# Four-layer graph network on 2,048 nodes: memsets, casts and order of work in the first layer's front

**Profile.** The page is one execution under the profiler, slowest core; times in us unless marked ns, Lnnn a source line. Parts: engine busy times, 40 slices in busy tenths (PEclk is TensorE's granted clock), DMA queues, the critical chain, the costliest instruction groups (busy, mean ns, idle before and its releaser), DMA issues.

```text
span 534.5 us, 6141 instructions
## 1 busy us (share of the span) xinstructions
PE 453.5 (85%) x2324; PEld 211.9 (40%) x2324; DVE 373.2 (70%) x579; ACT 276.6 (52%) x328; POOL 162.1 (30%) x106
## 2 busy tenths in 40 slices
PE   6786799999999999825988898786649599999997
PEld 1331222233333335402555666563336313222597
DVE  6678776331101006678999999998999998578575
ACT  2484775603333112378777777725786284655310
POOL 5353563510000002146888988840000000000000
PEclk9877999999999999966999999999897789999999
DMA  8993000000000000000000000000000000000001
GB/s 315 425 422 148 1 1 0 0 1 0 1 0 1 0 1 0 2 1 1 0 1 1 0 1 1 0 1 1 1 0 1 0 0 1 2 1 1 0 1 40
DMA packets 4171, 18.37 MB, mean 34 GB/s; under 512 B 1200, under 2 KB 1840, under 8 KB 2096
## 3 DMA queue, kind: packets, MB, share of 16 engines
q1 hardware_dynamic: 3696, 17.93, 8.2%
q10 hardware_dynamic: 448, 0.07, 0.1%
HBM read 17.47 MB, written 0.52 MB: 34 GB/s over the span
## 4 chain that ended last, share of the span: by engine, by line
PE 51%; DVE 35%; ACT 5%; issue 4%; POOL 4%; DMA 1%; ACTq 0%; DVEq 0%; POOLq 0%
PE ps L691 21%; DVE big L1415 7%; PE ps L928 4%; PE ps L801 4%; PE ps L661 3%; DVE big L1251 3%; PE ps L989 3%; DVE ps L1445 3%; DVE big L1278 2%; PE ps L651 2%; PE ps L932 2%; DVE big L1259 2%; PE ps L919 2%; DVE big L1238 2%; DVE big L1265 2%
## 5 line engine op out<-in xcount | busy, mean ns | idle before, releaser
L691 PE MATMUL ps<-big,ht 128*64 128x512 f32 x384 | 84.3, 594 | 0.0
L790 PE MATMUL ps<-big 128*128 128x512 f32 (+3 forms) x92 | 38.7, 536 | 24.2 <-DVE big L1265 24.1
L801 PE MATMUL ps<-big,feat 128*66 128x128 f32 (+3 forms) x368 | 58.1, 314 | 0.0
L1159 DVE TENSOR_TENSOR ht<-ps,st 128x512 f32<-128x512 f32 x6 | 4.2, 692 | 69.6 <-PE ps L704 69.6
L266 POOL TENSOR_TENSOR big<-big 128x1024 f32<-128x1024 f32 x16 | 43.6, 2726 | 29.4 <-ACT big L416 29.4
L508 ACT ACTIVATE big<-ps,st 128x1024 f32<-128x1024 f32 x32 | 35.5, 1114 | 30.0 <-PE ps L919 29.9
L801 PEld LDWEIGHTS ps<-big,feat 128*66 128x66 f32 x368 | 43.3, 138 | 17.9 <-issue 14.3
L1140 DVE TENSOR_REDUCE rowmax<-ps 128x1 f32<-128x1024 f32 x32 | 38.3, 1221 | 13.1 <-PE ps L651 12.6
L691 PEld LDWEIGHTS ps<-big,ht 128*64 128x64 f32 x384 | 26.9, 137 | 51.3 <-issue 51.3
L1445 DVE SCALAR_TENSOR_TENSOR ps<-big,st 128x1024 f32<-128x1024 f32 x32 | 41.3, 1293 | 7.8 <-ACT big L508 7.0
L352 ACT ACTIVATE big<-ps 128x512 f32 (+1 forms) x64 | 35.2, 595 | 16.0 <-PE ps L661 10.4
(11 more groups left out here) (248 smaller groups left out, 816.0 us busy)
## 6 DMA issues: line engine op xcount, KB each, us to landing
big<-in_adj_t SPq DMA_DIRECT2D x16, 1024.0 KB, 21.3
xs<-in_x SPq DMA_DIRECT2D x2, 256.0 KB, 3.2
out<-xs SPq DMA_DIRECT2D x4, 128.0 KB, 1.8
idf<-in_ident ACTq DMA_DIRECT2D x1, 64.0 KB, 3.2
w_sb<-in_w SPq DMA_DIRECT2D x1, 32.0 KB, 19.0
bias_sb<-in_bias SPq DMA_DIRECT2D x1, 32.0 KB, 19.4
sel_sb<-in_sel ACTq DMA_DIRECT2D x1, 2.0 KB, 3.6
wkq<-in_w_k ACTq DMA_DIRECT2D x1, 2.0 KB, 7.2
```

The source lines that it names most:

```text
L691: last = nc.tensor.matmul(ps[h * D:(h + 1) * D, 6 + n % 2, :], src, attn[:, j, c * CH:(c + 1) * CH], start=(j == 0), stop=(j == T - 1))
L790: last = nc.tensor.matmul(gram_bank(c)[:, s * P:(s + k) * P], xa[:, j * P:(j + 1) * P], xt[:, i * P:(i + k) * P], start=True, stop=True)
L801: return nc.tensor.matmul(ps[0:AUG, bank, (i % TC) * P:(i % TC + k) * P], src, w, start=first, stop=True, skip_group_check=True)
```

**Old kernel.**

- median of 3 runs (range): 537.26 us (534.17 to 538.16)
- the profiled execution, time: 536.26 us
- its span in the trace: 534.5 us
- TensorE matmuls, busy: 453.5 us (85%)
- VectorE, busy: 373.2 us (70%)
- ScalarE, busy: 276.6 us (52%)
- GpSimd, busy: 162.1 us (30%)

**Reference program.**

```python
h = jnp.maximum(_layernorm(x, axis=-1), 0.0)          # x: 2048 x 64
x = x + _L0_gnn_ref(h, adj, w_k, w_q)

def _L0_gnn_ref(h, adj, w_k, w_q):
    h = h - h.mean(axis=-1, keepdims=True)
    h = h / jnp.maximum(jnp.linalg.norm(h, axis=-1, keepdims=True), 1e-12)
    k = h @ w_k                                       # 2048 x 8
    q = h @ w_q
    a_att = jax.nn.softmax(k @ q.T / jnp.sqrt(8.), axis=-1)
    a = adj.astype(jnp.float32) * a_att
    a = a / a.sum(axis=-1, keepdims=True)
    result = a; fact = 1.0
    for i in range(2, 4):
        a = a @ a
        fact = fact * i
        result = result + a / fact
    return result @ h
```

**Modification.**

- The memsets of k_part and q_part write fp32 words in place of bf16 elements (for -1.0 a word that holds it twice); the memset of ht's lower half moves from GpSimd to the start of VectorE's program.
- Tile 13 is cast on GpSimd and leaves HIDDEN, tile 7 goes to ScalarE and into HIDDEN; GpSimd casts tiles 13, 14 and 15 in two halves each; no cast is left between the exponentials of the first chunk.
- ScalarE makes idb and less between its squares, behind a semaphore of their own; the root of the second half comes between the copies of the first and the second turned group.
- TensorE runs 26 dummy matmuls at seven steps of VectorE after the first six, where there were 18 at five steps.
- TensorE issues a chunk's shift row ahead of the next row-maximum group, and waits for its copy behind that group.

```diff
@@ -5,6 +5,7 @@
 
 
 from contextlib import ExitStack
+import struct
 
 import concourse.bass as bass
 from concourse import mybir
@@ -51,11 +52,11 @@
     return b % 2 == 1 or b == NB - 1
 HALF_DONE = 1 + max(c for c, chunk in enumerate(CHUNKS) if any(j < T // 2 for j, i in chunk))
 
-CAST = {"g": (0, 2, 5, 6, 7, 14, 15), "v": (3, 4), "a": (1, 8, 9, 10, 11, 12, 13)}
-
-HIDDEN = (1, 3, 4, 8, 9, 10, 11, 12, 13)
+CAST = {"g": (0, 2, 5, 6, 13, 14, 15), "v": (3, 4), "a": (1, 7, 8, 9, 10, 11, 12)}
+
+HIDDEN = (1, 3, 4, 7, 8, 9, 10, 11, 12)
 MASKS = [(c, j) for c in range(NC) for j in range(T) if j not in HIDDEN]
-AFTER = [(c, j) for c in range(2, NC) for j in HIDDEN if c == NC - 1 or j >= T - 6]
+AFTER = [(c, j) for c in range(2, NC) for j in HIDDEN if c == NC - 1 or j >= T - 7]
 HALF = N // 2
 
 ROUNDS = [(0, 0), (1, 0), (0, 1), (1, 1)]
@@ -68,6 +69,8 @@
 N8_AHEAD = 12
 ABSENT = 2.0 ** 60
 H_MAX = 8.1
+
+TWO_ONES = struct.unpack("<f", struct.pack("<I", 0xBF80BF80))[0]
 def runs(chunk, diagonal):
 
     out = []
@@ -173,7 +176,7 @@
         w_ready wt_ready wlo_ready wup_ready sum1_done step lift_ready lift2_ready wa_ready wh_ready wh_read wh_set
         best_ready bt_ready m_ready rows_ready row1_set row2_set aggt_ready aggt_set aggt_back z_ready zm_ready pe_ready
         absent_ready far_set sum2_done elu_ready elu_exp ln5_ready h3_ready parts_ready sum3_ready sum3_read y_ready out_done
-        norm_a norm_b tanh_a tanh_b wa_set xa_late less_set wup_late mask_ready coef_x along_x diff_ready dist_ready eps_set own_read kpart_ready x_late w_late xc_ready uc_ready sq_ready first_var first_std first_feat""".split()
+        norm_a norm_b tanh_a tanh_b wa_set xa_late less_set wup_late mask_ready coef_x along_x diff_ready dist_ready eps_set own_read kpart_ready x_late w_late xc_ready uc_ready sq_ready first_var first_std first_feat c_in ht_pad""".split()
         S = {n: sem(n) for n in names}
         adj_in = [sem(f"adj_in_{j}") for j in range(T)]
 
@@ -220,30 +223,30 @@
                              xs[:, q * TC:q * TC + TC, :]).then_inc(S["out_done"], 16)
             sp.wait_ge(S["out_done"], 16 * NC)
 
-        W_IN, W_LATE = 16 * 4, 16 * 5
+        W_IN, W_LATE = 16 * 2, 16 * 5
 
 
         @block.gpsimd
         def _(pool):
-            nc.gpsimd.memset(k_part[:, :], 0.0).then_inc(S["const_set"], 1)
-            nc.gpsimd.memset(q_part[:, :], 0.0).then_inc(S["const_set"], 1)
+            nc.gpsimd.memset(k_part[:, :].bitcast(F32), 0.0).then_inc(S["const_set"], 1)
+            nc.gpsimd.memset(q_part[:, :].bitcast(F32), 0.0).then_inc(S["const_set"], 1)
             nc.gpsimd.memset(feat[:, :, D:D + 1], 1.0).then_inc(S["const_set"], 1)
             nc.gpsimd.memset(half_col[:, :], 1.0).then_inc(S["const_set"], 1)
             nc.gpsimd.memset(ones[:, :], 1.0).then_inc(S["const_set"], 1)
             pool.wait_ge(S["const_set"], 5)
-            nc.gpsimd.memset(ht[D:P, :], 0.0).then_inc(S["const_set"], 1)
             for w in (wk_rep, wq_rep, w3_sb):
                 nc.gpsimd.memset(w[D:P, :, :], 0.0).then_inc(S["const_set"], 1)
             nc.gpsimd.memset(w2_sb[D:P, :], 0.0).then_inc(S["const_set"], 1)
+            pool.wait_ge(S["const_set"], 9)
+            nc.gpsimd.memset(q_part[MROW:KM, :].bitcast(F32), TWO_ONES).then_inc(S["const_set"], 1)
             pool.wait_ge(S["const_set"], 10)
-            nc.gpsimd.memset(q_part[MROW:KM, :], -1.0).then_inc(S["const_set"], 1)
-            pool.wait_ge(S["const_set"], 11)
 
             pool.wait_ge(S["feat_ready"], 1)
             for j in CAST["g"]:
                 pool.wait_ge(adj_in[j], 16)
-                nc.gpsimd.tensor_copy(mask8[:, j, :], adj_stage[:, j, :], saturate=False)\
-                    .then_inc(S["cast_g"], 1)
+                for a in (slice(0, HALF), slice(HALF, N)) if j >= T - 3 else (slice(0, N),):
+                    last = nc.gpsimd.tensor_copy(mask8[:, j, a], adj_stage[:, j, a], saturate=False)
+                last.then_inc(S["cast_g"], 1)
 
             for c, j in MASKS:
                 pool.wait_ge(S["exp_ready"], T * c + j + 1)
@@ -301,7 +304,9 @@
                 nc.scalar.activation(mask8[:, j, :], adj_stage[:, j, :], ACT.Copy,
                                      bias=-1.0 if j in HIDDEN else 0.0, saturate=False).then_inc(S["cast_a"], 1)
 
-            for dst, src in ((idf[:, :], ident), (sel_sb[:, :], sel), (wkq[:, 0, :], w_k), (wkq[:, 1, :], w_q)):
+            for dst, src in ((idf[:, :], ident), (sel_sb[:, :], sel)):
+                act.dma_start(dst, src).then_inc(S["c_in"], 16)
+            for dst, src in ((wkq[:, 0, :], w_k), (wkq[:, 1, :], w_q)):
                 act.dma_start(dst, src).then_inc(S["w_in"], 16)
             nc.scalar.preload_act_table_set("sqrt_and_others")
 
@@ -323,19 +328,21 @@
 
             square(sq, xc, 0, "xc_ready")
             square(sq, xc, 1, "xc_ready")
+            act.wait_ge(S["c_in"], 32)
+            nc.scalar.copy(idb[:, :], idf[:, :])
+            for n in range(4):
+                last = nc.scalar.activation(less[0:KP, n, :], idf[0:KP, 0:KP], ACT.Copy, scale=sel_sb[0:KP, n:n + 1])
+            last.then_inc(S["less_set"], 1)
             square(sq_2, ur, 0, "uc_ready")
             square(sq_2, ur, 1, "uc_ready")
             root("first_var", 1, st[:, 3, 0:HT], st[:, 2, 0:HT], "first_std")
             act.wait_ge(S["w_in"], W_IN)
-            act.wait_ge(S["const_set"], 11)
+            act.wait_ge(S["const_set"], 10)
             nc.scalar.copy(wk_rep[0:D, :, :], wkq[:, 0:1, :].to_broadcast([D, 9, EMB]))
             nc.scalar.copy(wq_rep[0:D, :, :], wkq[:, 1:2, :].to_broadcast([D, 9, EMB])).then_inc(S["wa_set"], 1)
-            transposed(0, (0, 1))
-            nc.scalar.copy(idb[:, :], idf[:, :])
-            for n in range(4):
-                last = nc.scalar.activation(less[0:KP, n, :], idf[0:KP, 0:KP], ACT.Copy, scale=sel_sb[0:KP, n:n + 1])
-            last.then_inc(S["less_set"], 1)
+            transposed(0, (0,))
             root("var_ready", 1, st[:, 3, HT:T], st[:, 2, HT:T], "std_ready")
+            transposed(0, (1,))
             k_rounding(0, 0)
             transposed(0, (2, 3))
             k_rounding(1, 0)
@@ -344,7 +351,7 @@
             k_rounding(1, 1)
             k_rounding(2, 1)
             nc.scalar.preload_act_table_set("exp_and_others")
-            for j in CAST["a"][:-1]:
+            for j in CAST["a"]:
                 cast(j)
             def weights_0(c, j):
 
@@ -355,8 +362,6 @@
             act.wait_ge(S["mrow_ready"], 1)
             nc.scalar.copy(k_part[MROW:KM, 0:CH], ps[MROW:KM, 7, :]).then_inc(S["mrow_set"], 1)
             for j in range(T):
-                if j == 6:
-                    cast(CAST["a"][-1])
                 if j in CAST["g"]:
                     act.wait_ge(S["cast_g"], CAST["g"].index(j) + 1)
                 elif j in CAST["v"]:
@@ -584,7 +589,7 @@
 
             pe.wait_ge(S["const_set"], 1)
             fill(6)
-            for steps, n in ((2, 3), (4, 4), (6, 4), (9, 4), (12, 3)):
+            for steps, n in ((2, 4), (4, 4), (6, 4), (9, 4), (12, 4), (15, 3), (17, 3)):
                 pe.wait_ge(S["step"], steps)
                 fill(n)
 
@@ -611,10 +616,11 @@
                                             start=False, stop=True, skip_group_check=True)
                 last.then_inc(S[done], 1)
 
-            pe.wait_ge(S["w_in"], W_IN)
+            pe.wait_ge(S["c_in"], 32)
             pe.wait_ge(S["first_feat"], 1)
             turn_features(0)
             pe.wait_ge(S["wa_set"], 1)
+            pe.wait_ge(S["ht_pad"], 1)
             replicate(0, 0)
             replicate(1, 0)
             pe.wait_ge(S["feat_ready"], 1)
@@ -706,13 +712,8 @@
                 last.then_inc(S["t0_ready"], 1)
 
             for m in range(8 * NC + 8 + AHEAD):
-                if m < 8 * NC:
-                    group_max(m)
                 n = m - 8 - AHEAD
-                if n < 0:
-                    fill_with_parts(6, 1)
-                    continue
-                if n % 8 == 0:
+                if n >= 0 and n % 8 == 0:
                     c = n // 8
                     pe.wait_ge(S["mcol_ready"], c + 1)
                     if c:
@@ -721,7 +722,13 @@
                         last = nc.tensor.matmul(ps[MROW:KM, 7, k * P:(k + 1) * P],
                                                 m_parts[:, TC * c + k, :], idb[:, :], start=True, stop=True)
                     last.then_inc(S["mrow_ready"], 1)
-                    pe.wait_ge(S["mrow_set"], c + 1)
+                if m < 8 * NC:
+                    group_max(m)
+                if n < 0:
+                    fill_with_parts(6, 1)
+                    continue
+                if n % 8 == 0:
+                    pe.wait_ge(S["mrow_set"], n // 8 + 1)
                 group_score(n)
                 if n >= 16:
                     propagate(0, n - 16)
@@ -1109,6 +1116,7 @@
                                 ps[0:KP, 4 + 2 * h:6 + 2 * h, :])\
```

(3 more changed lines are left out.)

**After the run.** Change in run time: -1.4%.

The changed kernel takes 529.21 us (median of 4 runs, 527.38 to 531.20), the kernel before beside it 536.65 us: 7.4 us less, ratio 0.9863 (95% interval 0.9824 to 0.9901). The forecast was 529.2 us. The profiled execution took 530.87 us, its span is 529.1 us.

A forecast was written before the change was run, and what follows sets the result against it. Up to about 52 us a chain of short waits bounds the kernel, from about 77 us TensorE. 2.4 + 1.3 + 1.5 + 1.1 + 1.0 + 1.2 = 8.5 us, less 0.5, gives 8 us: 529.2 us, range 525 to 534.

The forecast's parts named there:

- the seven terms: Front and later chunks: savings of 2.4, 1.3, 1.5, 1.1, 1.0 and 1.2 us, less 0.5 us for the second copy.
- the loss of 0.5 us on the second copy: ScalarE's copy of the second turned group, put later by the root ahead of it: 0.5 us taken off the sum.
- Memsets: 2.4 us less on VectorE's chain: VectorE's two tiny scalings of means, 1.79 and 0.92 us beside GpSimd's memset, fall to about 0.17 us each: 2.4 us less.
- Shift row ahead of the next group: 1.1 us: Before the first score: shift-row matmuls and copy, issued first, overlap the wait for a row maximum's late buffer: 1.1 us less.
- Later chunks give 0.5 us twice: Chunks after the first: the shift row's earlier issue saves 0.5 us in each of two, 1.0 us in the sum.
- Reached 3.7 us earlier it should fall before GpSimd's late casts: VectorE's copy of the maxima's parts, 1.74 us, comes before GpSimd's late casts and costs 0.2 us: 1.5 us less.
- Cast out of the exponentials: 1.2 us: First chunk: ScalarE's cast of tile 13 leaves the exponentials, where the chain stood still for 1.19 us: 1.2 us less.
- Dummy matmuls: 1.3 us through the clock: TensorE's first turn and replications: fills keep the clock up, about 0.8 us in eight transposes and some 0.5 us in replications.
- The root between the copies: nothing, or 0.4 us lost: ScalarE, between turned-group copies: readies features TensorE doesn't wait for, so no gain, or 0.4 us lost on the second copy.
- That seven ScalarE casts and the late GpSimd casts would hold the exponentials back: First exponentials and masks: casts delay them, the lead is waited away, time stays 538 us; chance of within 1%: 0.21.

**Why the prediction was right in its time, and where a step of it missed.**

The kernel got 7.4 us shorter (536.65 to 529.21 us) because the chain of short waits in the first layer's front ends sooner: the first transposes after the first propagation start 7.1 and 6.2 us earlier in two traces of the changed kernel (103.64 and 104.51 us in place of 110.75). The main cause that single removals show is the memsets, about 2.7 us; the shift row's order is the second, 1.3 us at that milestone. The time, the direction and the largest single term were right. Of the seven terms, the copy of the maxima's parts and the later chunks brought less than forecast, the cast's cost was put too low and was paid back elsewhere, the dummy matmuls were worth nothing in the end, and the loss of 0.5 us on the second copy didn't occur. They balanced.

- **Memsets: 2.4 us less on VectorE's chain. Right, and the main cause.** VectorE's scaling of the first means, a 128x8 operation, took 1.79 us beside a 1.80 us memset of GpSimd and 0.17 us without; the second 0.92 and 0.17 us. From VectorE's first operation on x to the first features it is 10.80 us in place of 13.17: 2.4 us, of which 2.2 show in the start time, as x landed 0.2 us later in that trace. With the memsets put back the kernel took 532.33 us, 0.9917 of the kernel before, where the whole change has 0.9863: about 2.7 us of the 7.4. The intervals just overlap (0.9887 to 0.9947 and 0.9824 to 0.9901), but the memset change alone, on the kernel before, was also clear of no change, 0.9959 (0.9931 to 0.9986). The Trainium skill, "SBUF — State Buffer", section "Who interferes with whom", has a tensor_scalar in a two-port mode and any GpSimd instruction exclude each other for a whole instruction; the stall and its end with the memset agree. The Trainium skill, "VectorE: DVE Perf Modes", section "Zero memsets can be issued as uint32 (trn2)", has a memset cost by the element, whatever its type. GpSimd's memsets agree here: 2,048 bf16 took 1.80 us and the same bytes as 1,024 fp32 0.95 us.
- **Shift row ahead of the next group: 1.1 us. Right, 1.3 us.** With this order alone undone, and the parts of the maxima ready at the same 44.4 us, the first score came 1.38 us later and the first transposes after the propagation 1.26 us later.
- **"Later chunks give 0.5 us twice": missed.** From the second chunk's shift row to the third's went 11.75 us before and 11.67 after, and all that followed won 0.1 us. With the order undone the second chunk took 11.97 us, so 0.3 us is the most that it gave there.
- **"Reached 3.7 us earlier it should fall before GpSimd's late casts": this step failed.** It is about the copy that makes the bf16 parts of chunk 0's maxima. The change itself gave GpSimd a cast that starts when tile 13 lands, at 42.15 us (41.99 in the second trace), and the copy came at 43.60 (42.31): it took 0.60 and 0.76 us in place of 1.73, not 0.2, and in the second trace the subtraction behind it took 0.93 us in place of 0.16. The five small operations there took 1.4 and 2.3 us against 2.5 before, and 1.0 us where tile 13 stayed on ScalarE. Forecast 1.5 us less, measured 1.1 and 0.2 us. Halves of a cast bound each wait to a half, but the next operation can then wait for the other half: with the memsets put back, the halves of tile 14's cast held two operations for 0.98 and 0.97 us. The Trainium skill, "SBUF — State Buffer", section "Who interferes with whom", has a VectorE instruction with two SBUF inputs contend with a GpSimd instruction that reads SBUF; the 0.93 us of the subtraction agrees.
- **Cast out of the exponentials: 1.2 us. The mechanism was right, the size too small, and it was paid back.** ScalarE's cast took 1.91 us amid the exponentials. With TensorE's clock full throughout, chunk 0 took 13.74 us with the cast and 11.75 us without, from shift-row copy to copy, and 12.59 and 10.97 us from its first score: the cast cost 1.6 to 2.0 us (the two kernels also differ in their dummy matmuls, which lie ahead of the chunk). But with the casts put back the kernel took 529.34 us, 0.9863 of before, no more than the changed kernel beside it (530.44 us, 0.9869). The casts together bring nothing measurable: the parts wait 0.4 to 1.3 us longer, and in both traces of the changed kernel the clock also fell in chunk 0.
- **Dummy matmuls: 1.3 us through the clock. Right where it was said, lost afterwards.** The eight transposes took 1.04 us in place of 1.88. From the first features to the last q part it is 15.9 and 15.4 us, against 16.5 in the kernel before and 17.4 with the new dummy matmuls taken out of the changed one, where the earlier features met the lower clock for longer. Yet that kernel took 529.9 us, 0.9882 of before, within the interval of the changed kernel's: there the clock fell before the turn of the features and not again, while in the changed kernel it fell later.
- **The root between the copies: nothing, or 0.4 us lost; the sum took 0.5 off. Nothing, as far as the traces show.** The second half's features were ready at 17.9 us in place of 22.3, and TensorE, still replicating, took them up at 20.5 us. ScalarE's new order has no run of its own, so no run gives its price.

What ties the casts and the dummy matmuls together is TensorE's granted clock. From 13 to 60 us the kernel before spent 17 us at its lower level, 1.2 GHz, both traces of the changed kernel 10 us, the one without the new dummy matmuls 7 us, the ones with the old casts 3.4 us, the one with the memsets alone 20 us (each worked out from the granted clock of 1 us stretches: twice what it lacks of 1.00). What such a fall costs is seen in chunk 0, from its first score to the next shift row: 10.97 us with the clock full (new dummy matmuls taken out), and in the two traces of the changed kernel, whose program for the chunk is the same, 12.10 us with 3.0 us at the lower level and 13.17 us with 5.1.

So the parts do not sum. Measured at the first transposes after the propagation against the second trace, the single removals cost 2.5 us (memsets) and 1.3 us (order), and gained 2.8 us (casts) and 2.1 us (dummy matmuls), while the whole change gained 6.2 us there; against the first trace each removal costs 0.9 us more or gains 0.9 us less. So somewhat over half of the gain goes, by single removals, to the memsets and the shift row's order; the rest belongs to the parts together and to where the clock happened to fall, and no run here divides it. The same program had the first fall at 29.1 us in one trace and at 31.1 us in the other. The Trainium skill, "TensorE: Matmul & The Clock Gate", section "What's actually happening", has the monitor of activity run free of the kernel's start, so that the same kernel is slow for different stretches from run to run; the two traces agree. The forecast of 8 us counted each part for itself, and that it met the 7.4 us is partly luck.

That seven ScalarE casts and the late GpSimd casts would hold the exponentials back did not come true: the last ScalarE cast ended at 43.9 us, ahead of the shift row's copy at 45.3, and the first exponential started at 47.4 us. It was near: with the new dummy matmuls taken out that cast ended at 45.7 us, and the copy started only then, at 45.76 us.

**What to carry to other kernels.**

A short operation of VectorE that takes ten times its usual length beside a GpSimd instruction is worth more than its share of the busy time, since it lies on a chain: look for what GpSimd runs there, make it shorter or move it to an engine that is idle. Before work is moved to GpSimd, see which small VectorE operations stand at the moment when its input lands; halves of a cast can still hold up one operation each. And where TensorE's clock rises and falls in a stage, two traces of the same program belong before any verdict on a microsecond: what dummy matmuls win at one place can be lost at the next fall.

**What the runs showed of the hardware that was not expected.**

- The same program, traced twice, had TensorE's lower clock from 29.1 to 36.0 and from 46.2 to 49.6 us, and from 31.1 to 34.5 and from 44.8 to 51.6 us. The first row-maximum matmul moved by 1.25 us.
- Up to 13 us the granted clock reads 1.00 in every trace, but in the changed kernel the first six dummy matmuls of 512 columns took 2.74 us, and six at 13.1 us took 1.47 us. The first is the pace seen at 0.50 elsewhere (two such matmuls took 1.06 us there, and 0.60 at 1.00), so the row is not to be trusted for the first microseconds.
- A subtraction on VectorE of 128x4 elements waited 0.93 us for a GpSimd cast, like the copies: not only copies and scalings are held up.
